# A two-layer tower on one core: attention scores and mask products on all 128 rows, a shorter ring of sequences and another written order of steps

**Trace summary.** The page is one execution under the profiler, slowest core; times in us unless marked ns, Lnnn a source line. Parts: engine busy times, 40 slices in busy tenths (PEclk is TensorE's granted clock), DMA queues, the critical chain, the costliest instruction groups (busy, mean ns, idle before and its releaser), DMA issues.

```text
span 1506.7 us, 26321 instructions
## 1 busy us (share of the span) xinstructions
PE 1365.2 (91%) x7966; PEld 826.2 (55%) x7966; DVE 1151.4 (76%) x4569; ACT 875.9 (58%) x1734; POOL 821.3 (55%) x977
## 2 busy tenths in 40 slices
...
DMA packets 83934, 90.17 MB, mean 60 GB/s; under 512 B 41938, under 2 KB 44818, under 8 KB 83794
## 3 DMA queue, kind: packets, MB, share of 16 engines
...
q0 software_dynamic: 4096, 4.20, 1.5%
...
## 4 chain that ended last, share of the span: by engine, by line
PE 57%; DVE 13%; DMA 8%; issue 5%; POOL 5%; SPq 2%; ACT 2%; POOLq 0%; DVEq 0%; another core or an unknown queue 0%; ACTq 0%
PE p_y L989 17%; PE p_h L846 11%; PE p_h L847 8%; PE p_a L900 3%; PE p_t L834 3%; DMA norms<-norm 3%; PE p_b L951 2%; PE p_t L841 2%; DMA wb<-gates 2%; DMA r_b<-norms 2%; PE p_b L944 2%; DMA gates<-gt 2%; DVE x L1183 2%; PE p_h L885 1%; PE p_a L865 1%
## 5 line engine op out<-in xcount | busy, mean ns | idle before, releaser
L1091 ACT ACTIVATE hid<-p_h,f_b 128x512 f32<-128x512 f32 x768 | 482.2, 686 | 294.7 <-PE p_h L847 293.1
L989 PE MATMUL p_y<-hid,f_w 128*64 128x512 f32 x1536 | 417.0, 623 | 19.7 <-DVE acc L1274 10.8
L823 POOL TENSOR_TENSOR acc<-acc,part 128x512 f32<-128x512 f32 x192 | 251.0, 1308 | 244.8 <-DVE part L1274 227.6
L846 PE MATMUL p_h<-xs,f_w_hi 128*128 128x512 f32 x768 | 340.5, 443 | 4.8 <-ACT hid L1091 3.0
L847 PE MATMUL p_h<-xs,f_w_lo 128*128 128x512 f32 x768 | 305.9, 398 | 0.0
L846 PEld LDWEIGHTS p_h<-xs,f_w_hi 128*128 128x128 f32 x768 | 146.0, 190 | 191.0 <-issue 131.4
L1274 DVE SCALAR_TENSOR_TENSOR part<-p_y,f_b,wb 128x512 f32<-128x512 f32 x192 | 142.6, 743 | 79.4 <-PE p_y L989 77.5
L1150 DVE TENSOR_SCALAR z<-h_ring,st,rs 128x64 f32<-128x64 f32 (+1 forms) x512 | 161.8, 382 | 17.1 <-POOL rs L810 7.3
L756 POOL TENSOR_TENSOR split<-z,split 128x256 fp32r<-128x256 f32 x128 | 97.0, 760 | 111.0 <-ACT split L1022 105.3
L847 PEld LDWEIGHTS p_h<-xs,f_w_lo 128*128 128x128 f32 x768 | 146.8, 191 | 19.6
L769 POOL DMA_INDIRECT xin<-in_L_tok_h_q,idx_all x128 | 127.1, 993 | 55.5 <-issue 33.3
(11 more groups left out here) (200 smaller groups left out, 2316.9 us busy)
## 6 DMA issues: line engine op xcount, KB each, us to landing
wb<-gates SPq DMA_DIRECT2D x128, 512.0 KB, 6.7
...
gates<-gt SPq DMA_DIRECT2D x256, 4.0 KB
...
xin<-in_L_tok_h_q,idx_all POOLq DMA_INDIRECT x128
...
```

The lines of the kernel that those rows point to most:

```text
L823: nc.gpsimd.tensor_tensor(acc[layer][q][:], acc[layer][q][:], part[layer][:, p % 2, :], ALU.add).then_inc(acc_ready[layer][p], 1)
L846: nc.tensor.matmul(dst, hi, moving, start=True, stop=False)
L989: last = nc.tensor.matmul(p_y[half * D:half * D + D, :], (w.f0_w2, w.f1_w2)[layer][:, 2 * p + half, c, :], hid[layer][:, s % (HID0, HID1)[ ...
L1091: last = nc.scalar.activation(hid[layer][:, s % bufs, half, :], p_h[pair][:, half, :], ACT.Gelu, bias=(w.f0_b1, w.f1_b1)[layer][:, 2 * p + ...
```

**Starting point.**

| | before |
|---|---|
| median of 3 runs | 1510.86 us (1508.03 to 1511.14) |
| the profiled execution's own time | 1508.57 us |
| its span | 1506.7 us, 26321 instructions |
| TensorE matmul (PE) busy | 1365.2 us, 91% |
| TensorE weight load (PEld) busy | 826.2 us |
| VectorE (DVE) busy | 1151.4 us, 76% |
| ScalarE (ACT) busy | 875.9 us, 58% |
| GpSimd (POOL) busy | 821.3 us, 55% |
| PE busy from 0 to 100 us | 66.55 us |
| PE busy from 100 to 300 us | 167.08 of 200 us, granted clock 0.78 and 0.90 |
| PE busy from 600 to 800 us | 191.09 of 200 us |
| DVE busy from 600 to 800 us | 174.34 of 200 us |
| PE busy from 1200 to 1400 us | 195.52 of 200 us |
| chain that ended last | PE 57%, DVE 13%, DMA 8% |

**Computes.**

```python
h = tok(x, outcomes, timestamps, ...)             # gather, projection, layer norm
h = h + attn0(layernorm(h))                       # a scan over the tokens of a sequence
h = h + ffn0(layernorm(h))                        # 8 experts, 64 -> 128 -> 64, top 2
h = h + attn1(layernorm(h))
h = h + ffn1(layernorm(h))                        # 8 experts, 64 -> 256 -> 64, top 2

def attn1(src, Wq, bq, Wk, bk, Wv, bv, Wo, bo):
    q, k, v = src @ Wq.T + bq, src @ Wk.T + bk, src @ Wv.T + bv
    mask = ((q[:, :, 0] != 0) & (k[:, :, 0] != 0))[:, :, None]
    scores = jnp.einsum('bid,bjd->bij', q, k) / sqrt(64)
    scores = jnp.where(mask, scores, -1e9)
    prob = jnp.where(mask, jax.nn.softmax(scores, axis=-1), 0.0)
    return jnp.einsum('bij,bjd->bid', prob, v) @ Wo.T + bo
```

**Change tried.** Five things are changed. The tiles of q and k have 128 rows in place of 64, the lower 64 set to zero once, so that SC's products take 128 rows. The mask's values lie in rows 0, 32, 64 and 96 of a 128x128 tile, written by four VectorE operations of 1x128 where one of 1x512 was, and one product with a 128x4 selector gives all four columns where four products were. The ring holds 13 groups and not 15. Three of the second layer's first products (U10, U12, U16) change between the two PSUM pairs. The list ORDER is written anew, with the same steps.

```diff
-PAIR = {"U": 1, "Y": 0, "U00": 1, "U01": 1, "U02": 1, "U03": 0, "U10": 0, "U11": 0, "U12": 1, "U13": 0, "U14": 1,
-        "U15": 0, "U16": 1, "U17": 1}
-RING = 15
+PAIR = {"U": 1, "Y": 0, "U00": 1, "U01": 1, "U02": 1, "U03": 0, "U10": 1, "U11": 0, "U12": 0, "U13": 0, "U14": 1,
+        "U15": 0, "U16": 0, "U17": 1}
+RING = 13
...
-    qt, kt = sb("qt", [D, GT]), sb("kt", [D, GT])
-    lv, pxt = sb("lv", [1, GT]), sb("pxt", [P, HT])
+    qt, kt = sb("qt", [P, GT]), sb("kt", [P, GT])
+    lv, pick_seq, pxt = sb("lv", [P, P]), sb("pick_seq", [P, G]), sb("pxt", [P, HT])
...
                 if step == "LT":
                     own.wait_ge(lv_ready, g + 1)
-                    for j in range(G):
-                        last = nc.tensor.matmul(p_on["LT"][:, j:j + 1], lv[:, j * P:(j + 1) * P], w.ones[0:1, 0:1],
-                                                start=True, stop=True)
-                    last.then_inc(lt_psum, 1)
+                    nc.tensor.matmul(p_on["LT"][:, 0:G], lv[:], pick_seq[:], start=True, stop=True).then_inc(lt_psum, 1)
...
-                    nc.scalar.activation(qt[:], p_on["QK"][0:D, :], ACT.Identity).then_inc(q_ready, 1)
+                    nc.scalar.activation(qt[0:D, :], p_on["QK"][0:D, :], ACT.Identity).then_inc(q_ready, 1)
...
+            for tile in (qt, kt):
+                nc.vector.memset(tile[D:P, :], 0.0)
+            for tile in (lv, pick_seq):
+                nc.vector.memset(tile[:], 0.0)
             nc.vector.memset(u[:], 0.0).then_inc(d_own, own.one())
             own.done()
+            for j in range(G):
+                nc.vector.memset(pick_seq[32 * j:32 * j + 1, j:j + 1], 1.0)
...
-                    nc.vector.tensor_copy(kt[:], p_on["QK"][D:P, :]).then_inc(moved_on["QK"][0], 1)
+                    nc.vector.tensor_copy(kt[0:D, :], p_on["QK"][D:P, :]).then_inc(moved_on["QK"][0], 1)
...
-                    nc.vector.scalar_tensor_tensor(lv[:], qt[0:1, :], 0.0, kt[0:1, :], ALU.not_equal, ALU.mult).then_inc(lv_ready, 1)
+                    for j in range(G):
+                        tile = slice(j * P, (j + 1) * P)
+                        last = nc.vector.scalar_tensor_tensor(lv[32 * j:32 * j + 1, :], qt[0:1, tile], 0.0, kt[0:1, tile],
+                                                              ALU.not_equal, ALU.mult)
+                    last.then_inc(lv_ready, 1)
```

More of the change, by code:

```diff
@@ L38 @@
[L38 to L42, removed]
@@ L273 @@
[L273 to L276 removed]
+ET.0 HI2.1 U.0 FT.5 SQ1.3 RD1.3 RU.0 RS1.3 S.0 CH.0 LO2.1 T2.1 GA.5 ET.1 H0.3 T1.4 CI.0 XT.4 PR.4 R1.0 FT.6 SQ1.4
@@ new lines @@
+RD1.4 RS1.4 R2.0 GA.6 T1.5 H0.4 U.1 XT.5 X.0 RU.1 GR.0 S.1 PM.0 CH.1 RS2.2 A.0 T1.6 HI3.0 XT.6 LO3.0 CI.1 Y.0 GA.7
+Z2.2 R1.1 YM.0 HI2.2 BN2.3 V.0 R2.1 LO2.2 VC.0 T2.2 X.1 QS.0 SS.0 ET.2 U.2 VE.0 RS4.0 T5.0 GR.1 RU.2 GA.8 H1.0 BN5.0
+S.2 PM.1 CH.2 A.1 HI3.1 LO3.1 RS2.3 CI.2 Y.1 R1.2 PR.5 RS5.0 Z2.3 YM.1 HI2.3 R2.2 T1.7 LO2.3 FT.7 SQ1.5 XT.7 BN2.4
+GA.9 T2.3 Z5.0 ET.3 U.3 X.2 HI5.0 RD1.5 RU.3 LO5.0 S.3 RS1.5 T4.0 CH.3 XS0.0 U00.0 H0.5 CI.3 GR.2 L00.0 R1.3 G0.0 PM.2
+U01.0 LG0.0 RS2.4 V.1 L01.0 R2.3 VC.1 TH0.0 A.2 GT0.0 QS.1 HI3.2 SS.1 LO3.2 GD0.0 VE.1 Z2.4 Y.2 RS4.1 BN2.5 HI2.4
@@ new lines @@
+S.5 P00.1 GD0.2 CH.5 D01.1 LO6.0 HB.0 WB0.2 T6.0 P01.1 U03.1 XA.0 CI.5 C01.1 D02.1 L03.1 U00.2 RD1.7 R1.5 P02.1 RS1.7
+QK.0 L00.2 D03.1 C02.1 H0.7 R2.5 QQ.0 U01.2 P03.1 KK.0 V.3 C03.1 L01.2 LV.0 SC.0 VC.3 TF0.1 QS.3 MX.0 GR.4 H2.1 EX.0
+BN6.1 D00.2 PM.4 RS6.1 U02.2 P00.2 SS.3 RS2.6 Z6.1 A.4 D01.2 L02.2 VE.3 LT.0 P01.2 PT.0 HI3.4 U03.2 CO.0 RS4.3 PC.0
+LO3.4 HI6.1 Z2.6 D02.2 C01.2 L03.2 T5.3 PX.0 LO6.1 Y.4 XC.0 HB.1 P02.2 HI2.6 LO2.6 OU.0 H1.3 D03.2 C02.2 BN5.3 T6.1
+P03.2 RS5.3 XA.1 BN2.7 T2.6 QK.1 C03.2 ET.6 YM.4 QQ.1 TF0.2 KK.1 H2.2 SC.1 LV.1 Z5.3 MX.1 HI5.3 LO5.3 X.5 T4.3 EX.1
@@ new lines @@
+RS4.7 TH0.6 RD1.9 T6.4 GT0.6 U00.6 RS1.9 XA.4 QK.4 L00.6 T5.7 P02.5 C01.5 GD0.6 H0.9 D03.5 QQ.4 C02.5 BN2.9 U01.6
+WB0.6 P03.5 RS2.9 PX.3 L01.6 KK.4 D10.1 H1.7 XC.3 SC.4 BN5.7 T7.2 C03.5 OU.3 Z2.9 XS1.2 D11.1 RS5.7 TF0.5 P10.1 U14.1
+HI2.9 LO2.9 H2.5 D12.1 L14.1 LV.4 T2.9 MX.4 D13.1 ET.9 O.3 EX.4 T1.11 P11.1 U15.1 GA.13 BN7.3 PR.10 Z5.7 D00.6 FT.12
+BN6.5 LT.4 U02.6 L15.1 CO.4 P00.6 G1.2 D01.6 L02.6 LG1.2 C11.1 U16.1 XT.11 SQ1.10 P01.6 RS7.3 HI5.7 S.8 TH1.2 L16.1
+RD1.10 U17.1 CH.8 RS1.10 D14.1 L17.1 Z7.3 LO5.7 PT.4 D15.1 RS6.5 PC.4 CI.8 HI7.3 T4.7 U10.2 LO7.3 XS0.7 P12.1 C01.6
@@ new lines @@
+R1.8 G0.7 L10.2 H0.10 U11.2 C12.1 BN2.10 D16.1 L11.2 R2.8 GT1.2 T7.3 D17.1 XS1.3 U12.2 P13.1 GD1.2 LG0.7 T1.12 C13.1
+L12.2 D02.6 X.8 GA.14 U00.7 XT.12 WB1.2 TH0.7 TF1.1 L00.7 G1.3 U13.2 LG1.3 GR.8 L13.2 P02.6 H4.1 TH1.3 U.9 GT1.3 ST.1
+C02.6 D10.2 RU.9 U03.6 PM.8 GD1.3 D11.2 L03.6 Z6.5 RS2.10 A.8 P10.2 S.9 HI6.5 HI3.8 WB1.3 U14.2 GT0.7 D12.2 L14.2
+LO6.5 U15.2 HB.5 LO3.8 GD0.7 Z2.10 T6.5 D13.2 L15.2 CH.9 PX.4 XA.5 WB0.7 Y.8 HI2.10 P11.2 XC.4 LO2.10 OU.4 CI.9 C11.2
+T2.10 D03.6 ET.10 U01.7 YM.8 R1.9 QK.5 L01.7 P03.6 U16.2 O.4 QQ.5 C03.6 D14.2 R2.9 L16.2 KK.5 U10.3 BN7.4 TF0.6 LV.5
@@ new lines @@
+RS7.4 L10.3 V.8 H2.6 SC.5 VC.8 X.9 U17.2 QS.8 D15.2 L17.2 MX.5 U11.3 P12.2 EX.5 GR.9 Z7.4 C12.2 D16.2 PM.9 SS.8 D17.2
+BN6.6 L11.3 VE.8 A.9 RS6.6 P13.2 LT.5 U.10 HI3.9 CO.5 RS4.8 HI7.4 Z6.6 T5.8 U12.3 RU.10 LO3.9 C13.2 H1.8 PR.11 HI6.6
+L12.3 BN5.8 LO7.4 TF1.2 FT.13 D10.3 LO6.6 SQ1.11 H4.2 RS5.8 Y.9 RD1.11 ST.2 T6.6 RS1.11 Z5.8 D11.3 XA.6 YM.9 HI5.8
+QK.6 HB.6 T1.13 QQ.6 P10.3 LO5.8 U13.3 XT.13 H0.11 GA.15 D00.7 L13.3 BN2.11 T4.8 U02.7 KK.6 XS0.8 P00.7 G0.8 L02.7 V.9
+LV.6 LG0.8 D12.3 VC.9 RS2.11 PT.5 TH0.8 GT0.8 D13.3 PC.5 T7.4 U14.3 P11.3 XS1.4 GD0.8 QS.9 Z2.11 G1.4 L14.3 D01.7
@@ new lines @@
+C11.3 U15.3 WB0.8 P01.7 PX.5 HI2.11 L15.3 LO2.11 LG1.4 D02.7 C01.7 XC.5 T2.11 U00.8 ET.11 P02.7 TH1.4 SS.9 GT1.4 L00.8
+C02.7 U16.3 OU.5 L16.3 U17.3 VE.9 O.5 GD1.4 D14.3 RS4.9 L17.3 BN7.5 T5.9 U03.7 H1.9 RS7.5 U10.4 WB1.4 L03.7 BN5.9 S.10
+Z7.5 L10.4 D15.3 RS5.9 CH.10 U11.4 HI7.5 LO7.5 PR.12 L11.4 T1.14 P12.3 FT.14 SQ1.12 GA.16 XT.14 CI.10 D03.7 U01.8
+RD1.12 R1.10 P03.7 SC.6 Z5.9 L01.8 D16.3 MX.6 HI5.9 R2.10 U12.4 EX.6 C12.3 D17.3 RS1.12 T7.5 P13.3 X.10 LT.6 D10.4
+C13.3 U.11 XS1.5 C03.7 L12.4 TF1.3 CO.6 D11.4 LO5.9 H0.12 RU.11 G1.5 BN2.12 GR.10 P10.4 LG1.5 U13.4 PM.10 TH1.5 S.11
@@ new lines @@
+L13.4 H4.3 RS2.12 A.10 D12.4 CH.11 ST.3 HI3.10 T4.9 D13.4 XS0.9 LO3.10 CI.11 TF0.7 Y.10 H2.7 R1.11 G0.9 P11.4 PT.6
+U14.4 Z2.12 PC.6 C11.4 D00.8 R2.11 L14.4 PR.13 YM.10 HI2.12 LO2.12 U02.8 FT.15 SQ1.13 LG0.9 T2.12 U15.4 L02.8 P00.8
+RD1.13 D01.8 X.11 RS1.13 ET.12 L15.4 T1.15 U.12 GA.17 TH0.9 XT.15 U16.4 P01.8 RU.12 H0.13 D02.8 L16.4 BN2.13 U00.9
+P02.8 GR.11 BN6.7 L00.9 GT1.5 C01.8 U17.4 RS6.7 U03.8 L17.4 PM.11 GD1.5 D14.4 C02.8 L03.8 Z6.7 U10.5 RS2.13 V.10 GT0.9
+HI6.7 WB1.5 L10.5 D15.4 VC.10 U11.5 GD0.9 LO6.7 P12.4 QS.10 T6.7 D03.8 L11.5 C12.4 SS.10 WB0.9 XA.7 P03.8 HB.7 A.11
@@ new lines @@
+VE.10 D16.4 RS4.10 Z2.13 HI3.11 QK.7 C03.8 LO3.11 HI2.13 T5.10 Y.11 QQ.7 H1.10 LO2.13 BN5.10 TF0.8 U01.9 H2.8 RS5.10
+D17.4 KK.7 L01.9 YM.11 T2.13 SC.7 ET.13 P13.4 PX.6 LV.7 U12.5 C13.4 XC.6 OU.6 L12.5 TF1.4 D10.5 MX.7 H4.4 EX.7 U13.5
+O.6 ST.4 D11.5 Z5.10 V.11 P10.5 LT.7 BN7.6 PT.7 D00.9 CO.7 L13.5 RS7.6 BN6.8 U02.9 P00.9 VC.11 RS6.8 S.12 PC.7 Z7.6
+D01.9 L02.9 QS.11 CH.12 U03.9 HI5.10 HI7.6 LO5.10 PR.14 L03.9 LO7.6 T4.10 U14.5 FT.16 P01.9 XS0.10 CI.12 SQ1.14 C01.9
+D12.5 L14.5 T7.6 D13.5 XS1.6 RD1.14 R1.12 SS.11 Z6.8 RS1.14 U15.5 VE.11 P11.5 HI6.8 G0.10 RS4.11 H0.14 L15.5 T5.11
@@ new lines @@
+D02.9 R2.12 BN2.14 C11.5 U00.10 P02.9 LO6.8 U16.5 H1.11 L00.10 C02.9 D03.9 BN5.11 L16.5 HB.8 LG0.10 T6.8 U17.5 RS5.11
+XA.8 P03.9 TH0.10 QK.8 X.12 L17.5 D14.5 C03.9 QQ.8 T1.16 U01.10 GA.18 XT.16 KK.8 TF0.9 L01.10 GR.12 Z5.11 H2.9 HI5.11
+G1.6 LV.8 U.13 LG1.6 D15.5 RU.13 PM.12 LO5.11 SC.8 TH1.6 P12.5 RS2.14 T4.11 GT1.6 A.12 XS0.11 D16.5 HI3.12 U10.6
+LO3.12 GD1.6 MX.8 C12.5 Y.12 L10.6 Z2.14 D17.5 EX.8 WB1.6 YM.12 PX.7 P13.5 U11.6 BN6.9 C13.5 LT.8 PT.8 GT0.10 D10.6
+RS6.9 L11.6 CO.8 GD0.10 Z6.9 XC.7 U12.6 HI2.14 PC.8 LO2.14 HI6.9 G0.11 L12.6 HB.9 T2.14 LG0.11 OU.7 WB0.10 LO6.9 D11.6
@@ new lines @@
+ET.14 O.7 TH0.11 TF1.5 P10.6 V.12 H4.5 S.13 VC.12 BN7.7 ST.5 T6.9 U13.6 QS.12 XA.9 CH.13 RS7.7 D00.10 L13.6 U02.10
+Z7.7 PR.15 CI.13 HI7.7 L02.10 LO7.7 T1.17 FT.17 P00.10 GA.19 R1.13 SS.12 SQ1.15 XT.17 U14.6 GT0.11 D01.10 L14.6 VE.12
+R2.13 T7.7 RD1.15 GD0.11 P01.10 QK.9 XS1.7 U03.10 QQ.9 D12.6 KK.9 L03.10 WB0.11 RS4.12 X.13 T5.12 G1.7 RS1.15 D13.6
+U.14 C01.10 P11.6 U15.6 LG1.7 RU.14 C11.6 D02.10 L15.6 H1.12 U00.11 TH1.7 P02.10 U16.6 L00.11 BN5.12 C02.10 D03.10
+H0.15 L16.6 RS5.12 U01.11 BN2.15 GR.13 P03.10 L01.11 LV.9 C03.10 SC.9 TF0.10 PM.13 U17.6 H2.10 RS2.15 A.13 L17.6 D14.6
@@ new lines @@
+MX.9 GT1.7 HI3.13 U10.7 EX.9 D15.6 LO3.13 GD1.7 Z2.15 Y.13 P12.6 PX.8 Z5.12 C12.6 LT.9 WB1.7 D16.6 XC.8 HI2.15 OU.8
+L10.7 LO2.15 CO.9 D17.6 YM.13 HI5.12 T2.15 LO5.12 P13.6 S.14 ET.15 O.8 U11.7 C13.6 CH.14 T4.12 V.13 L11.7 D00.11
+XS0.12 BN7.8 VC.13 TF1.6 CI.14 QS.13 U12.7 RS7.8 U02.11 L12.7 P00.11 R1.14 SS.13 PR.16 Z7.8 L02.11 D01.11 VE.13 H4.6
```

(97 more changed lines are left out.)

330 lines of the change are left out of this document (93 added, 237 removed).

**After the run.** New time over old: 0.965, so faster.

The changed kernel takes 1457.58 us, the median of 4 runs (1455.35 to 1460.07), against 1511.0 us before. The ratio is 0.965, with a 95% interval from 0.9628 to 0.9673: 53 us, or 3.5%, faster. The forecast was 1479 us.

A forecast was written before the change was run, and what follows sets the result against it. TensorE was taken to bound the kernel where the change acts. Savings of 1.12 us per group, 36 us over 32 groups, less 4 us, took 1511 us to 1479 us, with a range from 1459 to 1500 us.

The forecast's parts named there:

- TensorE bounds the kernel: Mid-run, TensorE was taken as the limit (busy 191.09 of 200 us, 600 to 800 us), so shorter steps save time.
- VectorE gets three more small operations per group: Extra VectorE work in each group; with the start of the run, 4 us were taken off the saving for it.
- the ramp at the start: The first 100 us, TensorE busy for 66.55 us and not the bound; part of the 4 us taken off.
- The order and the ring: New step order and ring of 13 groups: effect on TensorE's idle time put at nothing, only a wide range.
- The mask's products: In each group, one product with two passes replaces four with eight: some 0.84 us saved, late first pass included.
- The scores: With q and k on 128 rows, 1.41 us falls to the projection's 1.13 us: 0.28 us saved per group.
- The other side: Mid-run TensorE idle share rises from 4.5% to 8%, adding some 50 us: 1529 us; slower by over 0.2%: chance 0.08.

**Why the prediction was wrong.**

The direction was right; the size, 32 us for 53 us, was not, and the measured 1457.58 us lies below the range of 1459 to 1500 us. **The main cause of the measured time is the new written list (with its PSUM pairs and the ring of 13), which alone takes the old products from 1508.34 to 1476.76 us, 31 of the 53 us.** The products give 8.5 us in the old list and about 22 us in the new one; some 13 of the 53 us come only from both together.

- *"TensorE bounds the kernel, so a step that needs less of it lets nearly all that follow start earlier."* This step failed. With both product changes alone TensorE's busy time fell by 25.8 us (1365.2 to 1339.4), and its idle time rose by 15.3 us (141.5 to 156.8, each the span less the busy time): between 400 and 1400 us its waits for VectorE rose from 26.4 to 38.9 us. TensorE was busy for 96 to 98% in mid-run, but VectorE was at 87% (600 to 800 us) and takes its steps in a fixed order. That VectorE, so busy, can't catch up soon after a stop of its own is argued from this; that its stops and its work cost the gain is shown. VectorE's scans wait for the norms, a factor for each token that is stored and loaded again. With that wait taken away, the same products gave 18.9 us and not 8.5; with three of four mask writes left out, the kernel with the products gained 15 us more.
- *"VectorE gets three more small operations per group", for which, with the ramp at the start, 4 us were taken off.* This was far too little. The mask's values, written by four short operations per group, cost VectorE 46.8 us in place of 23.9 us. Taking three of the four writes away was worth 15 us. The ramp was read wrong as well, though the 4 us don't hang on it: TensorE was said to be busy for 66.55 of the first 100 us, and the trace has 33.83 us.

```profile
0.00:100.00 100.00, 33.83 (x158) 25.72 (x158) 32.58 (x130) 14.11 (x23) 67.03 (x71) 1.00 0.27 45
```

- *"The order and the ring change idle time in a way that I can't work out; I put nothing down for them."* This step failed too, and by more: the term was 0 and measured 31 us. The list alone brought TensorE's idle time between 400 and 1400 us from 34 to 13 us, and the granted clock in that stretch from 0.99 to 1.00. Over the whole execution, with the same matmuls, TensorE was idle for 18.3 us less and busy for 15.3 us less. A part could have been read from the profile: VectorE waited 23.4 us for the reload of the norms ahead of the scans, and the new list puts more steps between the end of the norms and the scans (40.7 places of the list on average for 33.0, and 9.6 steps of VectorE's own for 7.3, groups 4 to 27). With it the wait was 4.9 us. Without this wait the old list was 13 us faster. The ring itself was not what gave time: in neither trace does an engine wait for the store of the output, which is what frees a place in the ring.
- *The mask's products cost 0.98 us plus a late first pass, and one product 0.22 us: 0.84 us saved per group.* About right. From start to the next start they took 0.98 us, and the one product 0.24 to 0.25 us in the median.
- *The scores fall from 1.41 us on 64 rows to 1.13 us on 128 rows.* Right in kind, too large in size: 1.21 us, so 0.20 us saved and not 0.28. Done alone the change gave about 4 us, not clear of zero.
- *The other side: fewer groups in flight and another order raise the idle share from 4.5% to 8%.* The opposite came: from 600 to 800 us TensorE was busy for 194.66 of 200 us, against 191.09 us before, so the idle share fell to 2.7%.

The two large errors had opposite signs, and that the forecast came as near as 21 us is luck. The products were taken for 32 us where they give 8.5 us in the list that the rows came from, and the list for 0 us where it gives 31.

What stays open: the PSUM pairs, the ring and the order of the list were only run together, so that the 31 us is theirs together; and of it some 18 us are not traced to a single wait.
